# Two PSUM accumulations interleaved per weight tile in the mixture of experts

**Profile.** One profiled execution on the slowest core, in us unless ns is written; L12 is line 12 of the kernel. 1 busy time (PEld: TensorE's weight loads), 2 busy tenths in 40 slices (PEclk: granted clock), 3 DMA queues, 4 the chain that ended last, 5 costly groups with the idle time before them and its releaser, 6 DMA issues.

```text
span 9000.4 us, 94861 instructions; the slowest of 8 cores (8989.1 to 9000.4 us)
## 1 busy us (share of the span) xinstructions
PE 5424.1 (60%) x24914; PEld 2097.6 (23%) x24914; DVE 4434.9 (49%) x7166; ACT 1709.9 (19%) x2703; POOL 1454.7 (16%) x1363
## 2 busy tenths in 40 slices
PE   3656675775100000000028999999997999999997
PEld 1323232332000000000013333333332333333332
DVE  3222233113487887878853444444445444444444
ACT  2232321001411111111112111111111111111110
POOL 0000000000255554546500000000000000000000
PEclk8656567997555555555559999999998999999998
DMA  2000005442000000000004434444443444443343
GB/s 56 7 6 8 4 2 85 66 75 31 0 0 0 0 0 0 0 0 0 0 2 66 66 61 66 67 65 66 66 66 52 66 66 66 66 66 63 65 66 80
DMA packets 288703, 357.60 MB, mean 40 GB/s; under 512 B 33734, under 2 KB 214214, under 8 KB 288198
## 3 DMA queue, kind: packets, MB, share of 16 engines
q0 software_dynamic: 282944, 333.83, 23.8%
q1 hardware_dynamic: 5254, 17.69, 0.6%
HBM read 676.91 MB, written 8.39 MB: 76 GB/s over the span
## 4 chain that ended last, share of the span: by engine, by line
PE 54%; DVE 28%; issue 9%; ACT 3%; POOL 2%; DVEq 1%; DMA 1%; ACTq 0%; POOLq 0%; SPq 0%
PE pC L1015 11%; DVE h_t L700 10%; PE pA L984 10%; PE pB L984 10%; PE pD L1015 8%; DVE b_t L697 7%; DVE out_acc L1025 3%; PE pC L410 2%; PE pB L514 2%; PE pA L514 2%; ACT ptb L393 1%; DVEq L75 1%; PE pC L541 1%; PE pD L541 1%; PE pA L389 1%
## 5 line engine op out<-in xcount | busy, mean ns | idle before, releaser
L1015 PE MATMUL pC<-wst,h_half 128*128 128x512 bf16 x4096 | 1047.8, 377 | 216.0 <-DVE out_acc L1025 126.1
L994 DVE TENSOR_TENSOR h_half<-g_t,wrep 128x512 bf16<-128x512 bf16 x1024 | 436.1, 426 | 1423.4 <-ACT g_t L990 1423.4
L1015 PE MATMUL pD<-wst,h_half 128*128 128x512 bf16 x4096 | 1048.1, 377 | 50.7 <-DVE out_acc L1025 36.4
L676 PE MATMUL pC<-b_bf,sel_sb 16*128 16x512 bf16 x64 | 37.2, 581 | 1611.7 <-DVE brep L679 1611.7
L984 PE MATMUL pA<-fmA,wst 128*128 128x512 bf16 x4096 | 987.1, 384 | 12.7 <-DMA wst<-w 8.9
L984 PE MATMUL pB<-fmA,wst 128*128 128x512 bf16 x4096 | 969.4, 379 | 4.3 <-DVE h_half L994 2.1
L1025 DVE TENSOR_TENSOR out_acc<-pC,out_acc 128x512 f32<-128x512 f32 x1008 | 696.9, 691 | 504.4 <-PE pC L1015 484.9
L990 ACT ACTIVATE g_t<-pA,b1T 128x512 bf16<-128x512 f32 x512 | 351.9, 687 | 2852.7 <-PE pA L984 2828.9
L943 POOL DMA_DIRECT2D wst<-w x256 | 207.4, 810 | 4148.1 <-PE pA L984 1667.5
L1025 DVE TENSOR_TENSOR out_acc<-pD,out_acc 128x512 f32<-128x512 f32 x1008 | 696.9, 691 | 306.7 <-PE pD L1015 263.8
L706 POOL TENSOR_TENSOR y_t<-h_t,crep 128x512 bf16<-128x512 bf16 x512 | 590.0, 1152 | 1112.5 <-DVE h_t L700 1098.3
(11 more groups left out here) (170 smaller groups left out, 4228.4 us busy)
## 6 DMA issues: line engine op xcount, KB each, us to landing
wst<-w POOLq DMA_DIRECT2D x256, 1024.0 KB, 8.4
wgu_sb<-wgT POOLq DMA_DIRECT2D x24, 1024.0 KB, 9.0
wgu_sb<-wuT POOLq DMA_DIRECT2D x24, 1024.0 KB, 8.9
xr<-x SPq DMA_DIRECT2D x1, 8192.0 KB
xout<-xr SPq DMA_DIRECT2D x1, 8192.0 KB
wd_sb<-wdT POOLq DMA_DIRECT2D x1, 6144.0 KB, 43.3
wbuf<-wqT POOLq DMA_DIRECT2D x8, 256.0 KB, 5.2
wbuf<-wkT POOLq DMA_DIRECT2D x8, 256.0 KB, 4.9
```

The lines of the kernel that those rows point to most:

```text
L994: e.tensor_mul(o, i[:, :], w[:, :]),
L1015: e.matmul(o, l, r, start=s, stop=z),
```

**Old kernel.**

| what | before |
|---|---|
| timed, median of 2 | 9344.55 us (9236.66 and 9452.43) |
| profiled execution | 9002.01 us; span of its slowest core 9000.4 us |
| mean granted TensorE clock, every core | 0.789 |
| busy, share of the span | TensorE 60%, VectorE 49%, ScalarE 19%, GpSimd 16% |
| stretch 5000 to 9000 us (mixture of experts) | TensorE busy 3618.18 us, granted clock 0.98, VectorE 1816.92, ScalarE 659.79 |
| matmuls of the first product (L984) | 8192, TensorE idle before them 12.7 us (`pA`) and 4.3 us (`pB`) |
| matmuls of the second product (L1015) | 8192, idle before them 216.0 us (`pC`) and 50.7 us (`pD`) |
| weight loads (L984 and L1015) | one for each matmul, 96 to 98 ns each |

**Computes.**

```python
# --- layer 1, FFN: 8 experts, D = 1024, H = 4096, top 2 ---
gates = (jnp.einsum('bsd,de->bse', x, gate_w) + gate_b) / temperature
weights, indices = jax.lax.top_k(gates, TOP_K)
weights = jax.nn.softmax(weights, axis=-1)
h = jnp.einsum('bsd,edf->bsef', x, W1) + b1
h = jax.nn.gelu(h, approximate=False)
all_out = jnp.einsum('bsef,efd->bsed', h, W2) + b2
expert_out = jnp.take_along_axis(all_out, indices[..., None], axis=2)
out = jnp.sum(expert_out * weights[..., None], axis=2)
```

**Patch.** In both products the loop over the contraction is now outside the loop over the two PSUM buffers: each weight tile (`lh`) is used for two matmuls in a row, one into each buffer. Both accumulations of a pair start after both buffers are released, and both end with the last weight tile. The operations on the full buffers come after all matmuls of the pair in program order, in the same order as before. The numbers of matmuls, activations and vector operations, their shapes and the buffers are the same.

```diff
@@ -973,18 +973,20 @@
                     for hti in range(4):
                         hc = hh * 16 + hg * 4 + hti
                         hloc = hg * 4 + hti
+                        mmend = [None, None]
+                        for kk in range(NKC):
+                            lh = wst[par][:, kk * 512 + hti * 128: kk * 512 + (hti + 1) * 128]
+                            for tsub in range(2):
+                                pb = [c.pA, c.pB][tsub]
+                                rh = c.fmA[:, kk * T + th * 1024 + tsub * 512: kk * T + th * 1024 + (tsub + 1) * 512]
+                                mmend[tsub] = p.op("tensor", lambda e, o=pb.t[:, 0:512], l=lh, r=rh,
+                                                   s=(kk == 0), z=(kk == NKC - 1):
+                                                   e.matmul(o, l, r, start=s, stop=z),
+                                                   waits=ln_evs + [lw1, c.pA.ev_r, c.pB.ev_r] if kk == 0 else [])
+                        w_guardb[par] = mmend[1]
                         for tsub in range(2):
                             pb = [c.pA, c.pB][tsub]
-                            mm = None
-                            for kk in range(NKC):
-                                lh = wst[par][:, kk * 512 + hti * 128: kk * 512 + (hti + 1) * 128]
-                                rh = c.fmA[:, kk * T + th * 1024 + tsub * 512: kk * T + th * 1024 + (tsub + 1) * 512]
-                                mm = p.op("tensor", lambda e, o=pb.t[:, 0:512], l=lh, r=rh,
-                                          s=(kk == 0), z=(kk == NKC - 1):
-                                          e.matmul(o, l, r, start=s, stop=z),
-                                          waits=ln_evs + [lw1, pb.ev_r] if kk == 0 else [])
-                            pb.ev_w = mm
-                            w_guardb[par] = mm
+                            pb.ev_w = mmend[tsub]
                             gl = p.op("scalar", lambda e, o=g_t[tsub], i=pb.t[:, 0:512],
                                       b=b1T[:, hc * 8 + ei: hc * 8 + ei + 1]:
                                       e.activation(o[:, :], i, AF.Gelu, bias=b),
@@ -1003,26 +1005,28 @@
                     par = gi % 2
                     lw2 = w_evs[gi]
                     for ttl in range(8):
+                        mmend = [None, None]
+                        for kk in range(4):
+                            hloc = grp * 4 + kk
+                            lh = h_half[:, hloc * 1024 + ttl * 128: hloc * 1024 + (ttl + 1) * 128]
+                            for oh in range(2):
+                                pb = [c.pC, c.pD][oh]
+                                rh = wst[par][:, kk * D + oh * 512: kk * D + (oh + 1) * 512]
+                                mmend[oh] = p.op("tensor", lambda e, o=pb.t[:, 0:512], l=lh, r=rh,
+                                                 s=(kk == 0), z=(kk == 3):
+                                                 e.matmul(o, l, r, start=s, stop=z),
+                                                 waits=ph_evs + [lw2, c.pC.ev_r, c.pD.ev_r] if kk == 0 else [])
+                        w_guardb[par] = mmend[1]
                         for oh in range(2):
-                            pb = [c.pC, c.pD][(ttl * 2 + oh) % 2]
-                            mm = None
-                            for kk in range(4):
-                                hloc = grp * 4 + kk
-                                lh = h_half[:, hloc * 1024 + ttl * 128: hloc * 1024 + (ttl + 1) * 128]
-                                rh = wst[par][:, kk * D + oh * 512: kk * D + (oh + 1) * 512]
-                                mm = p.op("tensor", lambda e, o=pb.t[:, 0:512], l=lh, r=rh,
-                                          s=(kk == 0), z=(kk == 3):
-                                          e.matmul(o, l, r, start=s, stop=z),
-                                          waits=ph_evs + [lw2, pb.ev_r] if kk == 0 else [])
-                            pb.ev_w = mm
-                            w_guardb[par] = mm
+                            pb = [c.pC, c.pD][oh]
+                            pb.ev_w = mmend[oh]
                             oslice = out_acc[:, ttl * 1024 + oh * 512: ttl * 1024 + (oh + 1) * 512]
                             if first_e and hh == 0 and grp == 0:
                                 ea = p.op("vector", lambda e, o=oslice, i=pb.t[:, 0:512]:
-                                          e.tensor_copy(o, i), waits=[mm])
+                                          e.tensor_copy(o, i), waits=[pb.ev_w])
                             else:
                                 ea = p.op("vector", lambda e, o=oslice, i=pb.t[:, 0:512]:
-                                          e.tensor_add(o, i, o), waits=[mm])
+                                          e.tensor_add(o, i, o), waits=[pb.ev_w])
                             pb.ev_r = ea
                             oacc_evs.append(ea)
                     issue_w()
```

**Predicted.** It took the mixture of experts as bound by TensorE in the first product and one PSUM buffer's cycle in the second; 2800 us of waits on 9002 gave about 11800, put a little above at 11850 us, range 11500 to 12600.

**Outcome.** Change in run time: +35.6%.

The changed kernel took 12218.45 us (median of 11 runs, 12126.64 to 12290.89); the kernel before took 9221.9 (median of 10, 9001.74 to 9565.72). The ratio is 1.3563, with a 95% interval of 1.3504 to 1.3621: slower by a good third.

What follows compares the result with a forecast made beforehand.

Steps and rivals of the forecast that it cites:

- The drain becomes visible: Both products: buffers fill together, so TensorE waits; 3.67 us per tile (1556 us), 5.91 per pass (1244), together 2800 us.
- Sharing weights between neighbours gives nothing back: Both products: neighbouring matmuls share weights, but loads already hide, as back-to-back matmuls start 0.2175 us apart; no gain.
- The strongest way not to be slower: Shared weights speed the pair enough to pay for the waits, ending near 9300 us; needs 0.17 us per matmul, hardly believed.
- The clock: Longer TensorE pauses could drop the granted clock to the 1.2 GHz level, some 3500 us more at worst; one chance in eight.

**Why the prediction was right, and which term was off.**

The change made the kernel slower by a factor of 1.3563 (1.3504 to 1.3621), from some 9003 to some 12211 us (means of the executions that the ratio counts), because both PSUM buffers of a product are now filled at the same time. They become full together, their drains (the operations of ScalarE and VectorE that empty them) follow one another, and with only two buffers TensorE has nowhere to write meanwhile. On one core at full clock a tile of the second product went from 2.15 to 3.60 us, 1024 times, and a pass of the first (one filling of both its buffers) from 3.51 to 5.82, 512 times: 2668 of the 3116 us that this core lost. A run with the same order, the same joint wait and four buffers instead of two took 8646.41 us, less than the 9002.01 before (medians of all executions on that run's chip 8868.43 and 9205.51); so the drain that nothing covers is the cause, and not the interleaving.

- **The drain becomes visible: right.** The forecast was 3.67 us per tile and 5.91 per pass, 2800 us in all; 3.60, 5.82 and 2668 were measured. The difference is small and comes mostly from the queued drains: the gap between two operations on one engine had been taken as 0.18 us from the kernel before, and the second Gelu started 0.09 us after the end of the first, the second add 0.11 us after the first. A pass before had also been put at 3.48 us and took 3.51.
- **Sharing weights between neighbours gives nothing back: right for this kernel.** There are as many weight loads as before (24914), so a shared tile was still loaded for each matmul. At full clock matmul starts are about 0.216 us apart in either order (3.45 us for 16 in the run with four buffers), so no load was a cost that sharing could have removed. The strongest way not to be slower, a pair speeded up by the shared weights, did not occur.
- **The clock: the term that was mis-sized.** The prediction saw the clock as all or nothing, a fall to the lower level at one chance in eight and up to 3500 us, and its 11850 holds nothing for it. What came lies between: in a stretch of the first product the granted clock was 0.87, in one of the second 0.97, and the fall cost 446 us. That was shown by adding work: with four idle matmuls after each pair the clock of the mixture of experts rose from 0.92 to 0.98 and one core's span fell from 12116.4 to 11670.1 us (by some 500 us within the mixture of experts, which that run reached 53 us later), while a pass kept its 5.82 us and a tile its 3.60. The prediction had argued from layer 0's FFN, which keeps a clock of 1.00 though TensorE is busy for only 16.82 of 25 us and pauses for 0.95 to 1.62 us, as in this row of the kernel before:

```profile
1512.39 1.89 PE L514 MATMUL pB<-fmA,wgu_sb 128*128 128x512 bf16 x8 [1.19 <-DVE h_sb L526]
```

The busy share did not tell the clock: the changed kernel's first product, busy 46.21 of 70 us, was granted 0.87, its second, busy 32.59 of 60, 0.97. Nor did the length of the pauses alone: with the new order and a wait of each accumulation for its own buffer, pauses of 1.41 and 0.40 us per pass of the first product came with a clock of 0.91 over the mixture of experts; with the old order and the joint wait, one of 1.62 us per pass came with 0.97. What in the pattern of pauses lowers the clock stays open. The Trainium skill, in TensorE: Matmul & The Clock Gate, section "A second HAM failure mode: psum-queue depth-cycling", describes a kernel whose matmuls cycle through PSUM buffers with short idle times between the groups, and whose clock swings between its two levels for that. This trace agrees: matmuls of 0.38 and of 0.63 us within one pass.
- **The size.** 9002 and 2800, and a little more, made a forecast of 11850 us. The waits were 132 us less, the clock 446 more: one core ended at 12116.4. The median of the timed runs, 12218.45, lies 100 higher still: the slowest core counts, and in that run the cores were granted 0.778 to 0.788 of the clock, against 0.796 on this core. That the time still lies within 11500 to 12600 is owed to the width of the range, not to a term for a partial fall of the clock.
- **The joint wait: harmful by itself, but not what made this loss.** It looks guilty, since it is new. With the old order and the joint wait one core took 10772.3 us, between its 9000.4 before and 12116.4 after: 1772 of the 3116 us. But with the new order and a wait of each accumulation for its own buffer the kernel still took 11874.22, ratio 1.3011 (1.2777 to 1.3245). In the new order the second matmul needs the other buffer anyway, so its wait cannot be avoided by writing it elsewhere.

**What to carry to other kernels.**

Two PSUM buffers hide a drain only while they are at different stages: one filling, one draining. Before interleaving accumulations over several buffers to reuse a weight tile, count the buffers: the set being filled and the set being drained must both fit, else the whole drain chain (here 2.19 us of idle TensorE per pass of the first product) stands between one set and the next; and look first whether the weight loads cost anything at all. When a change opens pauses on TensorE, price a partial fall of the clock too; here neither the busy share nor the length of the pauses by itself agreed with the granted clock in all runs, and a run with a few idle matmuls in the pauses showed what it cost.

**What was not expected of the hardware.**

- Adding 6144 matmuls of 128x512 made the kernel faster, 11812.17 us (median) against 12218.45, since the clock stayed up.
- In the changed kernel the first product, with TensorE idle for 2.19 us between bursts of 16 matmuls, was granted 0.87, while the second, idle 1.70 us between bursts of 8, was granted 0.97. The clock comes back within a burst: in one slowed pass the matmuls last 0.63 us at its beginning and 0.38 at its end.
- Shorter pauses did not always bring the clock back. With the old order and the joint wait, bursts of 16 matmuls and one pause of 1.62 us were granted 0.97 over the mixture of experts on one core; with the new order and a wait of each accumulation for its own buffer, 16 matmuls and pauses of 1.41 and 0.40 us came with 0.91. So neither the longest pause nor the number of matmuls between pauses explains the difference by itself; what does was not separated.
